# Two more of a tile's edge chunks are multiplied as a rounded and a remaining part

## The diff under test

The places 1 and 7 leave `WHOLE`, so `SPLIT` has 14 places instead of 12 (`NS` is 14), and all loops over `SPLIT` follow. The number of slots of `high` and `low` (`PARTS`) stays 8, so the place that takes a given slot is another for most places.

```diff
-WHOLE = (1, 4, 7, 9, TAIL)
+WHOLE = (4, 9, TAIL)
 SPLIT = tuple(c for c in range(CH) if c not in WHOLE)
 NS = len(SPLIT)
 PARTS = 8
```

## The computation

```python
# layer 0 (gnn_ref), x: (6250, 512), s/d: (100000,), d sorted
agg = segment_sum(x[s], d, num_segments=n)
cnt = segment_sum(ones, d, num_segments=n)
agg = agg / maximum(cnt, 1.0)[:, None]
h = x @ w_self.T + agg @ w_neigh.T + bias
hn = (h - mu) * rsqrt(var + LN_EPS) * gamma + beta
x = layernorm(x + relu(hn))
# layer 1: h = layer_norm(x); mean of h[src] over the edges of a node
out = relu(mean @ W_l.T + b_l + h @ W_r.T) + x
x = layernorm(x + out)
```

## Where the time went without the edit

| | us |
|---|---|
| median of 3 runs (lowest to highest) | 2138.03 (2137.86 to 2142.63) |
| the profiled execution, its own time | 2138.49 |
| its span in the trace | 2136.6 |
| TensorE busy (matmuls) | 1888.0 (88%) |
| GpSimd busy | 1574.4 (74%) |
| VectorE busy | 1401.1 (66%) |
| ScalarE busy | 1130.5 (53%) |
| DMA, mean rate | 232 GB/s |

### Its profile

The page is one execution under the profiler, slowest core; times in us unless marked ns, Lnnn a source line. Parts: engine busy times, 40 slices in busy tenths (PEclk is TensorE's granted clock), DMA queues, the critical chain, the costliest instruction groups (busy, mean ns, idle before and its releaser), DMA issues.

```text
span 2136.6 us, 31093 instructions
## 1 busy us (share of the span) xinstructions
PE 1888.0 (88%) x6264; PEld 1039.1 (49%) x6265; DVE 1401.1 (66%) x2948; ACT 1130.5 (53%) x2110; POOL 1574.4 (74%) x1632
## 2 busy tenths in 40 slices
PE   4899989999999999898968889888898888889887
PEld 3555555555555555555534444444444444444443
DVE  5677777777777677676646666666666666666664
ACT  2455555555555555555445545555555554555554
POOL 6777777777777777777467777777777777777773
PEclk9999999999999999999979999999999999999999
DMA  8888888888888888888567777777877777777774
GB/s 249 263 239 250 243 242 244 244 248 243 243 250 241 246 239 244 243 241 243 165 175 232 223 235 230 232 233 225 237 224 233 231 223 238 223 232 227 232 236 133
DMA packets 212721, 495.36 MB, mean 232 GB/s; under 512 B 83565, under 2 KB 83565, under 8 KB 212306
## 3 DMA queue, kind: packets, MB, share of 16 engines
q0 software_dynamic: 129360, 424.14, 66.3%
q1 hardware_dynamic: 83330, 70.93, 11.5%
HBM read 469.34 MB, written 25.60 MB: 232 GB/s over the span
## 4 chain that ended last, share of the span: by engine, by line
PE 33%; DMA 21%; POOL 15%; ACT 11%; issue 10%; DVE 10%; SPq 0%; ACTq 0%; POOLq 0%; DVEq 0%
POOL rows L346 15%; PE psH L472 14%; DMA rows<-z,wsrc 13%; DVE low L728 8%; PE psA L463 8%; ACT high L542 7%; DMA rows<-x,wsrc 7%; PE psA L464 5%; PE psA L467 4%; ACT squares L547 1%; PE psX L503 1%; PE psC L452 1%; ACT aT L564 1%; DVE hot L715 1%; ACT zo L590 1%
## 5 line engine op out<-in xcount | busy, mean ns | idle before, releaser
L728 DVE TENSOR_TENSOR low<-rows,high 128x512 fp32r<-128x512 f32 x1200 | 827.3, 691 | 647.9 <-ACT high L542 643.3
L542 ACT ACTIVATE high<-rows 128x512 fp32r<-128x512 f32 x1200 | 749.0, 629 | 856.6 <-DMA rows<-x,wsrc 421.8
L346 POOL DMA_INDIRECT rows<-z,wsrc x808 | 783.8, 970 | 278.6 <-issue 184.1
L346 POOL DMA_INDIRECT rows<-x,wsrc x808 | 788.4, 976 | 252.7 <-issue 131.8
L463 PE MATMUL psA<-high,hot 128*125 128x512 f32 x1200 | 681.3, 568 | 118.4 <-DVE low L728 102.1
L464 PE MATMUL psA<-low,hot 128*125 128x512 f32 x1200 | 481.3, 401 | 0.0
L463 PEld LDWEIGHTS psA<-high,hot 128*125 128x125 f32 x1200 | 227.3, 189 | 474.6 <-DVE low L728 252.2
L467 PE MATMUL psA<-rows,hot 128*125 128x512 f32 x800 | 433.4, 624 | 10.9 <-DMA rows<-z,wsrc 10.7
L452 PE MATMUL psC<-ones,hot 128*125 128x2 f32 x800 | 357.9, 447 | 75.4 <-DVE low L728 57.2
L472 PE MATMUL psH<-w,aT 128*125 128x512 f32 x800 | 411.8, 598 | 0.7 <-ACT aT L564 0.7
L472 PE MATMUL psH<-w,xT 128*125 128x512 f32 x800 | 411.2, 597 | 0.8 <-ACT xT L556 0.8
(11 more groups left out here) (87 smaller groups left out, 730.6 us busy)
## 6 DMA issues: line engine op xcount, KB each, us to landing
rows<-x,wsrc POOLq DMA_INDIRECT x808, 3.8
rows<-z,wsrc POOLq DMA_INDIRECT x808, 4.8
xT<-xcol SPq DMA_DIRECT2D x50, 250.0 KB, 4.0
xs<-x SPq DMA_DIRECT2D x50, 250.0 KB
z<-zo SPq DMA_DIRECT2D x50, 250.0 KB
xs<-z SPq DMA_DIRECT2D x50, 250.0 KB
out<-zo SPq DMA_DIRECT2D x50, 250.0 KB
w<-wT SPq DMA_DIRECT2D x2, 2048.0 KB, 15.7
```

The lines of the kernel that those rows point to most:

```text
L346: pool.indirect_dma_start(rows[:, c, :], None, table[L], bass.IndirectOffsetOnAxis(ap=wsrc[:, column:column + 1], axis=0), engine_sem=s_de ...
L542: act.activation(high[:, i % PARTS, :], rows[:, c, :], ACT.Copy).then_inc(s_high, 1)
L728: v.tensor_tensor(low[:, i % PARTS, :], rows[:, c, :], high[:, i % PARTS, :].bitcast(F32), ALU.subtract).then_inc(s_low, 1)
```

## Forecast, written ahead of the run

GpSimd's issue of gathers bounds the kernel: 1600 at 1.25 us make 2000 of 2138 us. The change's terms sum to zero on that path, so no change: 2136 us, 8 times in 10 between 2126 and 2150.

## Measured

About level: a run takes 0.39% more time than it did.

The changed kernel took 2142.4 us (median of 20 runs) against 2133.8 us (20 runs of the kernel before): a ratio of 1.0039, 95% interval 1.003 to 1.0048. It is slower, by about 8 us. The profiled execution had a span of 2144.9 us, 8.3 us more than before, so the traces show a difference of the size to be explained. Both profiled executions lie 4 to 5 us above the median of their kernel (2138.49 and 2146.75 us), and the granted TensorE clock was 0.982 in both, so the clock does not make the difference.

A forecast was written before the change was run, and what follows sets the result against it.

The forecast's parts named there:

- GpSimd sets the pace, and its waits are not the matter: Steady work: 1600 gathers at 1.25 us make 2000 of 2138 us; gaps never over 0.3 us, so faster TensorE starts none earlier.
- a microsecond or so each time that GpSimd stands still: As a layer drains: the only place where a lighter TensorE can give time back, a microsecond or so each time.
- None of this is on GpSimd's path: the sum there is zero.: Whole change: added roundings (126 us), added subtractions (138 us) and the 200 unsplit products removed from TensorE leave GpSimd's time unchanged.
- an engine's spare time: ScalarE and VectorE, 53% and 66% busy: room for the added 1.3 and 1.4 us in a tile of some 20 us.
- Nothing in the rows ties the stretch to the chunks: Gathers of 1.26 instead of 0.95 us, about one a tile in the first layer: not tied to chunks the change touches.
- its rival: Added VectorE and ScalarE work stretches one more gather per tile by 0.31 us: 31 us, 2169 us; given little, slower 0.18.

## Looking back

### Why the prediction was wrong

The prediction was no change, 2136 us. Measured was 1.0039 of before (1.003 to 1.0048), a small but certain loss, to which it had given a chance of 0.18. That the 2142.4 us lie within its range of 2126 to 2150 is partly luck: it started from 2138 us, and the kernel before took 2133.8 in twenty runs.

**The main cause.** A gather that GpSimd starts while VectorE is in one of the subtractions that make `low` (both inputs in SBUF) gets on only when the subtraction has ended: it then takes 0.82 us from that end, instead of 0.95 us in all. With place 1, the second of a tile's 16 chunks, split as well, VectorE has a subtraction more just ahead of the second layer's bias step and the one-hot of the second group; the subtraction of place 2 slips by about 0.6 us into the start of a gather, in 47 of 50 tiles instead of none, and costs 14.8 us there. Fewer stretches elsewhere and shorter gaps give a part back: all gathers together are busy for 11.3 us more, and the span grows by 8.3. Shown by order alone: with all the work of the change kept and only the subtraction of place 2 put ahead of that one-hot, the kernel took 0.9999 of before (0.9989 to 1.0009) and 4 tiles were held; the same order without the change took 0.9998, so the order is no gain of its own.

**Right: GpSimd sets the pace, and its waits are not the matter.** The prediction said that GpSimd's gathers, 1.25 us apart, carry the time and that a lighter TensorE starts none of them earlier. TensorE's matmuls fell from 1888.0 to 1841.1 us of busy time, and the gaps ahead of the gathers stayed at 0.3 us in steady work. The lighter TensorE gave back 3.0 us in gaps, 2.2 of them at the start and 0.3 between the layers, about as the prediction allowed (a microsecond or so each time that GpSimd stands still).

**Wrong: "None of this is on GpSimd's path: the sum there is zero."** This is the step that failed: the added VectorE work put 14.8 us onto GpSimd's gathers at one place. The prediction looked for waits ahead of a gather and took an engine's spare time (VectorE 66% busy) for room. A gather can be held inside its own duration by another engine, and then it is not spare time that counts but where in the 1.25 us an operation lies. Gather, rounding and subtraction run in step: in 8 of the 12 split places of the second layer before, place 2 among them, the subtraction was typically over 0.16 to 0.17 us ahead of the next gather, so a push of 0.6 us made it collide.

**Wrong: "Nothing in the rows ties the stretch to the chunks."** The prediction named the right mechanism as its rival, more work that stretches a gather by 0.31 us, and gave it little chance; its price, one more per tile in both layers, 31 us, was far too much, because the regular stretch came in one layer (14.8 us) and fewer stretches elsewhere paid part of it. But the stretched gather that it quoted, at 625.55 us of the kernel before, had its cause beside it in the timeline:

```profile
624.71 0.68 DVE L715 TENSOR_TENSOR hot<-psI,key 128x512 fp32r<-128x512 f32 x1
...
625.31 0.68 DVE L728 TENSOR_TENSOR low<-rows,high 128x512 fp32r<-128x512 f32 x1
625.55 1.26 POOL L346 DMA_INDIRECT rows<-x,wsrc  x1 [0.30 <-issue]
```

The subtraction stands behind a one-hot, runs as the gather starts, and ends 0.44 us later: 0.44 + 0.82 = 1.26. The change adds 200 operations of just this kind, which tied the stretch to it. This one was place 6's, and regular: in the first layer of the kernel before, place 6's subtraction stands behind a one-hot and held a gather in 46 of 50 tiles, 14.5 us.

**What stays open.** Place 7 split alone took 1.0014 of before (1.0003 to 1.0025); its trace has 5.6 us more gather time in the first layer, at no fixed place, but is of an execution 4.8 us above that kernel's median, and why was not tried. Single traces can't settle a loss of 3 us: with place 2's subtraction put ahead of the one-hot and nothing split in addition, the kernel took 0.9998 of before, yet its trace has 7.8 us less gather time. Place 1 split alone took 1.0021 of before, some 4 us, less than its 14.1 us at place 2 would give, and what makes the stretches elsewhere fewer when a regular one is added was not isolated. An attempt to make the collision without the change, by a VectorE operation more ahead of place 2's subtraction, did so in 16 of 50 tiles with 0.41 us and in 7 with 0.81 us, and neither time differs from before.

### What to carry to other kernels

Where one engine issues work back to back, look at the spread of its own durations (0.95 and 1.26 us here), not only at its waits, and lay the timeline of the other engines over the long ones before calling it unhindered. Work added to an engine with spare time can still cost if it moves one operation into the wrong phase of the engine that sets the pace; here an exchange of two neighbours in VectorE's order took the whole loss back. The like collision at place 6 of the first layer, 14.5 us, is in every kernel here, and to move it was not tried.

### What the runs showed of the hardware

An indirect gather that GpSimd issues is held by a VectorE `tensor_tensor` with two SBUF inputs that is already running: of 350 gathers over 1.0 us in two traces, 347 had such a subtraction over their start, and all 311 that started more than 0.04 us into one, with more than 0.2 us of it left, were held. The 41 that started in its first 0.04 us were not held; the subtraction then took 0.72 to 0.76 us instead of 0.69. Some 900 gathers that started under long VectorE operations with an input in PSUM were not held. A subtraction that starts behind a gather's start does not hold it: 112 began within 0.3 us behind one, and the only two of those gathers over 1.0 us had an earlier subtraction over their start.

The Trainium skill, "SBUF — State Buffer", section "Who interferes with whom", says that a VectorE instruction with two SBUF inputs contends with a GpSimd instruction that reads SBUF, through a read interface that they share, and that one with at most one SBUF input outside certain modes does not. This case's traces agree with both halves, by the counts above. The same section tells of a probe in which `tensor_tensor` was not seen to stall a DMA's issue; here, where the gather takes its row numbers from SBUF, it does, by up to 0.5 us.
